# Depthwise steps behind the last softmax: five in the preparation instead of ten, the others later

## The diff under test

In the preparation's last stretch, steps stand in five slots instead of ten; ScalarE copies and also shifts them, in four slots of their own, and VectorE has no shifts in the preparation. The forward part gets 20 steps and the mixing 32. The statistics of the first image pair come five slots sooner, the load of image 2 goes to the forward part, and so does the load of weight tile 2. The stores of the band wait for each half by itself.

```diff
--- before.py
+++ after.py
@@ -91,8 +91,8 @@
 RIMMED = [_s + PERIOD + 1 for _s in START]
 CONV_AT = (7, 11, 13, 14)
 COPY_AT = (3, 6, 9, 12, 14)
-SHIFT_FROM = START[-1] + 23
-LAST_CONV_AT = (17, 23, 24, 25, 26, 27, 28, 29, 30, 31)
+LAST_COPY_AT = (18, 19, 21, 22)
+LAST_CONV_AT = (17, 24, 25, 26, 27)
 
 
 def order_steps():
@@ -138,8 +138,8 @@
 SP_AT = {37: ["band_out"], 38: ["bands_in"]}
 LAST_AT = {26: 25, 27: 26, 28: 26, 29: 27, 30: 27, 31: 27, 32: 28, 35: 28, 36: 29, 37: 30, 38: 31, 39: 32}
 DENSE_AT = 14
-PAIR_AT = START[-1] + 28
-IMAGE_AT = {START[-1] + 11: 0, START[-1] + 20: 1, START[-1] + 31: 2}
+PAIR_AT = START[-1] + 23
+IMAGE_AT = {START[-1] + 11: 0, START[-1] + 20: 1}
 UNITS = HW // P
 QTR = P // 4
 CG = C // QTR
@@ -148,7 +148,7 @@
 QCG = CG // T
 CHUNK = TURNS // T
 
-COPY_AHEAD, EXPAND_AHEAD, AHEAD = 2, 2, 3
+EXPAND_AHEAD, AHEAD = 2, 3
 
 
 def plan_copies():
@@ -157,16 +157,14 @@
     for s, n in enumerate(SLOT_STEP):
         if n is not None:
             copied, done = max(copied, n + 1), n
-        if s >= SHIFT_FROM:
-            copied = max(copied, done + COPY_AHEAD + 1)
-        elif s > PERIOD and s % PERIOD in COPY_AT:
+        if s - START[-1] in LAST_COPY_AT if s >= START[-1] + PERIOD else s > PERIOD and s % PERIOD in COPY_AT:
             copied = max(copied, min(copied + 1, done + XR + 1))
         plan.append(copied)
     return plan
 
 
 COPIED = plan_copies()
-ACT_SHIFTS = COPIED[SHIFT_FROM - 1]
+ACT_SHIFTS = COPIED[-1]
 
 
 def x_ring():
@@ -181,9 +179,9 @@
 
 
 
-PLACES = [("pair", 0), ("pair", 0), ("pair", 0), ("mean", 0), ("var", 0), ("rows", 0, 4), ("rows", 0, 11),
-          ("columns", 0, 1), ("columns", 0, 6), ("pair", 1), ("pair", 1), ("pair", 1), ("mean", 1), ("var", 1), ("rows", 1, 7),
-          ("columns", 1, 2), ("columns", 1, 7), ("after", 1)]
+PLACES = ([("rows", 0, 3), ("rows", 0, 7), ("rows", 0, 11), ("rows", 0, 15)]
+          + [("columns", 0, 2), ("columns", 0, 5), ("columns", 0, 8), ("columns", 0, 10)] + [("pair", 1)] * 5
+          + [("mean", 1), ("var", 1), ("rows", 1, 7), ("columns", 1, 2), ("columns", 1, 7), ("after", 1), ("after", 1)])
 FORWARD_STEPS = len(PLACES)
 
 HALFK = H // 2 + 1
@@ -651,10 +649,10 @@
             known, done = [-1], [-1]
 
             def band_out(b):
-                sp.wait_ge(p_band, TPAIRS * JW * (b + 1))
                 rows = P if b < OWN else BLOCK_PAIRS // TPAIRS + 1
                 dst = conv.band[b, 0:BROWS * PAIRN * WIN].rearrange("(r p t w) -> t p r w", r=BROWS, t=TPAIRS, w=WIN)
                 for t in range(TPAIRS):
+                    sp.wait_ge(p_band, TPAIRS * JW * b + JW * (t + 1))
                     sp.dma_start(dst[t, 0:rows], bandw[0:rows, t].rearrange("p j c u q -> p (j c) (u q)")
                                  ).then_inc(conv.band_stored, 16)
 
@@ -765,7 +763,7 @@
                 b_in, q_in = divmod(T * b + q + XSLOTS, T)
                 if b_in < IMGS:
                     load_x(act, b_in, q_in)
-                elif b == IMGS - 1 and q:
+                elif b == IMGS - 1 and q in (1, 2):
                     spectral.load_weights(act, q - 1)
 
             def normalise(b):
@@ -809,8 +807,7 @@
 
             def both_copies(m):
                 conv.copy(act, m)
-                if m < ACT_SHIFTS:
-                    conv.shift_by_act(act, m)
+                conv.shift_by_act(act, m)
 
             for s, n in enumerate(SLOT_STEP):
                 if s == DENSE_AT:
@@ -825,7 +822,7 @@
                     conv.upto("copy", n, both_copies)
                     conv.evacuate(act, n)
                 conv.upto("copy", COPIED[s] - 1, both_copies)
-                if s == PAIR_AT + 4:
+                if s == PAIR_AT + 2:
                     pair.take_root(act, 0)
 
         @block.vector
@@ -1018,7 +1015,6 @@
                 pieces[f"half_turn{q}"] = lambda b, q=q: turn(b, q, half)
                 pieces[f"rest_turn{q}"] = lambda b, q=q: turn(b, q, rest)
 
-            conv.next["shift"] = ACT_SHIFTS
             for s in range(len(SLOT_STEP)):
                 if s == 4:
                     dve.wait_ge(heads_in, NHEAD)
@@ -1026,12 +1022,11 @@
                     dve.wait_ge(consts_in, NCONST)
                 for piece, b in pieces_at(s, DVE_AT, pieces):
                     piece(b)
-                conv.upto("shift", COPIED[s] - 1, lambda m: conv.shift(dve, m))
                 if s == PAIR_AT:
                     pair.stats(dve, spectral, 0)
+                if s == PAIR_AT + 1:
+                    pair.deviation(dve, pair_ps, 0)
                 if s == PAIR_AT + 2:
-                    pair.deviation(dve, pair_ps, 0)
-                if s == PAIR_AT + 4:
                     pair.variance(dve, pair_ps, 0)
             pair.normalise(dve, spectral, 0)
 
@@ -1171,7 +1166,7 @@
                     piece(b)
                 if s == PAIR_AT + 1:
                     pair.group_mean(pe, pair_ps, 0)
-                if s == PAIR_AT + 3:
+                if s == PAIR_AT + 2:
                     pair.group_var(pe, pair_ps, 0)
                 if n is not None:
                     conv.products(pe, n, 0)
@@ -1216,12 +1211,16 @@
                     conv.upto("load", n + XLATE, lambda m: conv.load(sp, m))
                     conv.store(sp, n)
                     conv.upto("bands", (n + 1) // GSTEPS + BR - 1, lambda g: conv.load_bands(sp, g))
-                    if n + 1 == BLOCK_DONE[-1]:
-                        spectral.load_image(sp, conv, IMGS - 1)
-
+                    for i in range(IMGS - 2, IMGS):
+                        if n + 1 == BLOCK_DONE[i]:
+                            spectral.load_image(sp, conv, i)
+
+            conv.upto("load", EARLY + XLATE - 1, lambda m: conv.load(sp, m))
             for b in range(PAIRS):
                 for place in ("pair", "mean", "var"):
                     steps(place, b)
+                if b:
+                    spectral.load_weights(sp, 2)
                 for i in range(NH):
                     steps("rows", b, i)
                 sp.wait_ge(h_done, NH * (b + 1))
@@ -1245,6 +1244,8 @@
                 for n in steps_at(*place):
                     conv.upto("shift", n + AHEAD, lambda m: conv.shift(dve, m))
 
+            conv.next["shift"] = ACT_SHIFTS
+            conv.upto("shift", EARLY + AHEAD - 1, lambda m: conv.shift(dve, m))
             for b in range(PAIRS):
                 shifts("pair", b)
                 if b:
@@ -1267,6 +1268,7 @@
                     conv.upto("copy", n + AHEAD, lambda m: conv.copy(act, m))
                     conv.evacuate(act, n)
 
+            conv.upto("copy", EARLY + AHEAD - 1, lambda m: conv.copy(act, m))
             for b in range(PAIRS):
                 steps("pair", b)
                 steps("mean", b)
```

## What the kernel has to compute

```python
def _L0_conv_ref(x, K_w, K_b, conv0_w, conv0_b, ln_w, ln_b, conv1_w, conv1_b):    # x is _gn(x)
    key = einsum('bchw,oc->bohw', x, K_w) + K_b            # 49 logits for each pixel
    key = softmax(key over pixels)
    filters = einsum('bcn,bnk->bck', query, key)           # a 7x7 filter for each channel
    filters = relu(layernorm(conv0_w @ filters + conv0_b) * ln_w + ln_b)
    filters = conv1_w @ filters + conv1_b
    return depthwise_conv_7x7(x, filters)

def _L1_conv_ref(x, weights1, weights2):                   # x is _gn(x)
    x_ft = fft2(x)
    out1 = einsum('bixy,ioxy->boxy', x_ft[:, :64], w1)
    out2 = einsum('bixy,ioxy->boxy', x_ft[:, -64:], w2)
    return real(ifft2(concat(out1, zeros, out2)))

x = x + _L0_conv_ref(_gn(x), ...)      # (16, 512, 64, 64), float32
x = x + _L1_conv_ref(_gn(x), ...)
```

## Baseline

| | before |
|---|---|
| time, median of 3 | 886.74 us (886.65 to 889.81) |
| the profiled execution: its own time | 887.58 us |
| its span, slowest core (6) | 885.8 us (cores 858.1 to 885.8) |
| granted clock, cores 0 to 3 | 0.815 to 0.827 |
| granted clock, cores 4 to 7 | 0.744 to 0.764 |
| busy share PE, DVE, ACT, POOL | 70%, 46%, 37%, 32% |
| DMA | 184.48 MB, mean 208 GB/s |
| DMA issue sizes | step input 315.0 KB, step store 256.0 KB, bands of four steps 512.0 KB, weights 2048.0 KB |

### Its profile

The page is one execution under the profiler, slowest core; times in us unless marked ns, Lnnn a source line. Parts: engine busy times, 40 slices in busy tenths (PEclk is TensorE's granted clock), DMA queues, the critical chain, the costliest instruction groups (busy, mean ns, idle before and its releaser), DMA issues. The chain is left out here.

```text
span 885.8 us, 22832 instructions; the slowest of 8 cores (858.1 to 885.8 us)
## 1 busy us (share of the span) xinstructions
PE 618.9 (70%) x10066; PEld 435.6 (49%) x10066; DVE 408.6 (46%) x778; ACT 326.6 (37%) x435; POOL 282.3 (32%) x429
## 2 busy tenths in 40 slices
PE   0388889599979995254489395677787667666745
PEld 0137738565865694142266183454444444445545
DVE  2688679358856840432451522333233233332226
ACT  0004532005412652424586565333353353333100
POOL 0001121102302322344696365335444464541000
PEclk9986676757666777556688676777676798889878
DMA  7872801922183466504667756999999999999659
GB/s 228 252 208 70 312 1 25 292 113 81 52 266 93 103 169 222 154 27 104 133 161 200 263 168 203 274 307 328 314 320 309 310 297 332 316 346 322 244 117 293
DMA packets 105306, 184.48 MB, mean 208 GB/s; under 512 B 48568, under 2 KB 66744, under 8 KB 102136
## 3 DMA queue, kind: packets, MB, share of 16 engines
q1 hardware_dynamic: 79288, 83.12, 35.1%
q10 hardware_dynamic: 25920, 99.91, 33.4%
HBM read 152.33 MB, written 30.68 MB: 207 GB/s over the span
## 5 line engine op out<-in xcount | busy, mean ns | idle before, releaser
L375 PE MATMUL conv_ps<-xs,ws 128*32 128x256 f32 x2048 | 170.0, 488 | 35.7 <-issue 15.4
L302 POOL TENSOR_TENSOR xs<-xs,edge_rows 128x448 f32<-128x448 f32 x64 | 61.8, 966 | 407.5 <-DVE xs L349 232.9
L349 DVE COPY xs<-xs 64x2496 f32<-64x2496 f32 x52 | 83.2, 1602 | 198.6 <-ACT xs L330 198.4
L330 ACT COPY xs<-xs 32x2512 f32<-32x2512 f32 x64 | 146.3, 2287 | 44.3 <-DMA xs<-in_x_steps 21.5
L375 PEld LDWEIGHTS conv_ps<-xs,ws 128*32 128x32 f32 x2048 | 75.9, 135 | 116.5 <-issue 75.1
L1554 PE MATMUL m_ps<-xt,xr 128*32 128x64 f32 x4224 | 85.1, 243 | 46.5 <-issue 45.2
L1554 PEld LDWEIGHTS m_ps<-xt,xr 128*32 128x32 f32 x4224 | 77.3, 125 | 58.4 <-issue 55.5
L321 POOL TENSOR_TENSOR ws<-bands,ch_mask 128x256 f32<-128x256 f32 x128 | 95.1, 764 | 16.6 <-DMA bands<-band 16.6
L849 DVE BATCH_NORM_STATS2 stats<-xt 128x6 f32<-128x512 f32 x128 | 78.1, 678 | 38.6 <-DMA xt<-in_x_pix 38.6
L1093 PE MATMUL z_ps<-xt,kws 32*64 32x512 f32 x1024 | 80.2, 775 | 6.6 <-DVE kws L886 6.6
L341 ACT ACTIVATE stage<-conv_ps,cbias 128x256 f32<-128x256 f32 x128 | 53.5, 470 | 67.1 <-PE conv_ps L375 66.1
(11 more groups left out here) (138 smaller groups left out, 655.2 us busy)
## 6 DMA issues: line engine op xcount, KB each, us to landing
xt<-in_wts ACTq DMA_DIRECT2D x31, 2048.0 KB, 16.2
xt<-in_x_pix ACTq DMA_DIRECT2D x11, 2048.0 KB, 14.6
xs<-in_x_steps SPq DMA_DIRECT2D x64, 315.0 KB, 7.3
y_rest<-stage SPq DMA_DIRECT2D x48, 256.0 KB, 8.4
xt<-in_x_pix SPq DMA_DIRECT2D x5, 2048.0 KB, 16.9
bands<-band SPq DMA_DIRECT2D x16, 512.0 KB, 7.5
spec<-xh SPq DMA_DIRECT2D x2, 2112.0 KB, 12.0
y_blk<-stage SPq DMA_DIRECT2D x16, 256.0 KB, 3.8
```

The lines of the kernel that those rows point to most:

```text
L302: self.nc.gpsimd.tensor_tensor(rows, rows, self.edge_rows[:].unsqueeze(3).broadcast_to([P, PAIRQ, 2, WO - 4]), ALU.add).then_inc(self.rimm ...
L330: self.nc.scalar.copy(self.xs[X_AT[n]][QP:2 * QP, :, 0:ERUN - 1], self.xs[X_AT[n]][0:QP, :, 1:ERUN]).then_inc(self.copied, 1)
L349: self.nc.vector.tensor_copy(self.xs[X_AT[n]][2 * QP:4 * QP, :, 0:ERUN - 3], self.xs[X_AT[n]][0:2 * QP, :, 2:ERUN - 1]).then_inc(self.shif ...
L375: ins = self.nc.tensor.matmul(self.ps[n % 2][QP * q:QP * (q + 1), part], lhs, rhs, start=s == 0, stop=s == 1)
```

## A guess before measuring

The prediction took a serial chain, not an engine, to bound the kernel where the change acts. Preparation -50, forward part +3 and mixing +7 gave -40, or -36 with 4 us for contention: 850 us expected, range 833 to 870.

## Timing with the edit

Change in run time: -2.8%.

The changed kernel takes 863.1 us (median of 4 runs, 856.55 to 864.65) against 886.69 us; the ratio is 0.972 (95% interval 0.968 to 0.976), so 23.6 us or 2.7% less. The profiled execution took 862.18 us.

The account below looks back on a forecast made before the run.

Parts of the forecast that it names:

- The main cause: Preparation's last stretch: bound by a serial chain, not an engine; norm operations queue behind late-loaded steps, VectorE standing 15.7 us.
- The first term: Softmax to image rows: preparation ends near 375, 50 us sooner; the 21 us stretch ahead of the image rows also goes.
- the wait ahead of the second pair: Forward part: the last image's later load and two more steps ahead of the second pair give back some 9 us.
- The small terms: Give-backs: 12 us between first pair's rows and columns, 3 for one step behind, 7 in the mixing.
- Four more steps between the first pair's rows and columns: Forward part: these steps give back some 12 us.
- One step behind the second pair: Forward part: one step behind gives back 3 us.
- Three more steps in the mixing: Mixing: 2.2 us each, 7 in all, at 317 GB/s with the DMA engines full.
- the 4 added for contention: Whole sum: 4 us more for contention of stores and image loads, turning -40 into -36.
- the forward part before as 122 us: Forward part: 122 us before the change, staying near 125 after it, so +3 in the sum.

## Looking back

### Why the prediction had the direction and most of the size

The prediction said 850 us (833 to 870) for a measured 863.1: a gain of 36 forecast, 23.6 measured.

**The main cause was named rightly.** In the kernel before, a layer norm of a few small operations ran interleaved with depthwise steps on five in-order queues, and these steps' inputs were not loaded yet. On core 6 the input of one landed at 356.7 us; VectorE stood 15.7 us before its shift with the norm's operation behind it, and TensorE 16.3 us. The change takes five steps out, has the rest loaded and, ahead of the norm, copied and shifted; from the softmax's sum to the first image row it takes 61.3 us instead of 131.7. With this schedule alone, the weight tile and the band's stores as before, the kernel took 0.973 of the time, the whole change 0.972. So the schedule is the cause, not the weight tile or the split wait. The load of image 2, which moved with the steps, has no run of its own; in the kernel before (core 6) SyncE issues it from 417.6 to 423.2 us, 41 us behind the start of the last dense product, and VectorE is still normalising the first pair until 425.1, so it held neither the norm nor, on that core, the end of the preparation.

**It was not one queue, and each part counts.** The runs give the stretch from sum to first image row in steps: 131.7 us before; 117.7 with ten steps but every shift on ScalarE (total ratio 0.985); 76.8 with five steps and VectorE free, but the last two not copied ahead (0.991); 61.3 with the copies ahead. Moving the shifts off VectorE wins 14 us and moves a wait to ScalarE (21.4 us on a root of 0.2 us); taking five steps out, with the first pair's statistics sooner, wins some 41 more, and copying ahead another 15.5. The totals don't follow in this order. With only the shifts moved to ScalarE, the kernel gains 1.5%, over half of what the whole change gains, for 14 us. With the steps taken out but not copied ahead it gains only 0.9%, for 55 us, because the later steps cost time in the forward part and the mixing.

**The first term was right.** The prediction had the end of the preparation 50 us sooner and the 21 us ahead of the image rows gone, 71 in all; measured 70.4, from the softmax's sum to the first image row. Most of it (48.8) lies behind the dense product, not ahead of it (21.2). In the kernel before, the filling and storing of the last band, the last image's steps and the first pair's statistics all stood behind the late steps too.

**The term that was mis-sized: the wait ahead of the second pair.** The prediction gave 9 us for the later last image and two more steps ahead of the second pair. It measured 24.9 (28.6 us before, 53.5 after). The wait has two parts, told apart by where the second pair's statistics start on VectorE. From the end of the first pair's columns to these statistics the median core takes 13.8 us before and 38.7 after; from there to the image rows both take 14.8.

The larger part is the two steps. The prediction had counted their products, and not where they stand: VectorE must finish their shifts before the second pair's statistics, the shifts wait for ScalarE's copies, and these for inputs that SyncE issues only at 436 to 443 us, behind the last image's load and a spectrum store of 2112 KB. Here are SyncE's issues (core 4 of after) and ScalarE's copies that wait:

```profile
422.29 0.37 SPq L258 DMA_DIRECT2D y_blk<-stage  x1
422.76 0.55 SPq L276 DMA_DIRECT2D bands<-band  x1
427.13 3.70 SPq L403 DMA_DIRECT2D xt<-y_blk  x2
430.89 5.25 SPq L1231 DMA_DIRECT2D spec<-xh  x1
436.18 0.44 SPq L251 DMA_DIRECT2D xs<-in_x_steps  x1
```

```profile
419.12 2.28 ACT L328 COPY xs<-xs 32x2512 f32<-32x2512 f32 x1 [7.72 <-DMA xs<-in_x_steps]
421.42 0.84 ACT L339 ACTIVATE stage<-conv_ps,cbias 128x256 f32<-128x256 f32 x2
...
444.80 2.28 ACT L328 COPY xs<-xs 32x2512 f32<-32x2512 f32 x1 [13.02 <-DMA xs<-in_x_steps]
```

The image took at most 9.8 us from issue to landing, so it was there by 438; the statistics began at 451.8. With two of the five steps moved between the second pair's rows, and nothing else changed, the wait fell by 13.7 us to 39.8 and the kernel to 851.56 us (0.964 of before; the forecast was 0.959).

The rest, 39.8 us against 28.6 before, is the image. With the two steps moved, the statistics start 24.8 us behind the columns' end, and on all eight cores it is the image's landing that releases them. Its load is issued 10.9 to 16.8 us behind the columns' end in this kernel and the changed one, and 11.7 to 14.2 us ahead of it in the kernel before:

```profile
466.52 6.96 SPq L405 DMA_DIRECT2D xt<-y_blk  x2
```

(core 6 of before, whose columns end at 479.3). The load needs the last step of the image's block stored. In the changed kernel TensorE has that step's product ready by 414.4 us, but ScalarE evacuates it only at 421.4, behind a copy that waits 7.7 us for a later step's input (above; 3.5 to 8.2 us on the eight cores). No run takes this wait out by itself. So the image alone costs 11 us, more than the 9 given for it and the two steps together. Both parts are the fault that the change removes in the preparation, put back at another place; the prediction saw it in the one and not in the other. The Trainium skill (DMA: Bandwidth & Descriptors, "Anatomy of one DMA — SWDGE (gpsimd) path") says that DMA engines do not wait on semaphores and that any such wait happens on the issuing sequencer; the trace agrees, as the store leaves SyncE at 422.29 us, when ScalarE's evacuation has just ended, and what stands behind it in the queue leaves only then.

**The small terms.** Four more steps between the first pair's rows and columns: 12 forecast, 9.9 measured. One step behind the second pair: 3, and 3.1 measured. Three more steps in the mixing: 7, and 6.9 measured, as the DMA engines stay full there; that it fits so closely is partly luck, as the mixing with its 29 steps took 3.5 us less in the kernel with only the shifts moved than in the kernel before. This is the window of core 4 after the change (busy us of PE, PEld, DVE, ACT, POOL; clock, DMA share, GB/s):

```profile
600.00:650.00 50.00, 34.19 (x796) 20.41 (x788) 17.03 (x23) 22.84 (x25) 23.01 (x30) 0.83 1.01 309
```

TensorE's granted clock is 0.83 there (0.68 on core 6 before the change) and its busy time 34.2 us (36.7 before), while the rate is 309 GB/s (317 before): the mixing does not hang on TensorE's clock. Core 3 of the kernel before, in the same execution as core 6, had a clock of 0.86 and 307 GB/s in this window. The Trainium skill (DMA: Bandwidth & Descriptors, "Where 436 GB/s comes from") puts the limit of the HBM side at about 358 GB/s for a core; the 309 and 317 measured lie below it, in a stretch of loads and stores mixed. The weight tile moved into the forward part made no difference there (53.5 us with it, 54.6 without, for the wait ahead of the second pair). The forecast was 13.1 us too low; the 15.9 us missing in that wait, less the 4 added for contention, are nearly all of it. The prediction also gave the forward part before as 122 us; from the end of the preparation to the mixing's first step it is 125.1 on core 6 (425.55 to 550.67 us). The sum uses only the difference, +3, and is not touched by that.

**What stays open.** How much of the image's lateness goes away when ScalarE evacuates the block's last step ahead of the waiting copy, and whether the spectrum store beside the image's load costs anything, has no run of its own.

### What to carry to other kernels

Work that fills gaps of a latency-bound chain is free only if it can't wait itself: before a filler is put ahead of a chain's small operation, ask on every in-order queue that both share whether its input is loaded and its copies are made. Moving the blocked instruction to another engine wins part and moves the wait; taking the unready work out, and preparing the rest ahead, removes it. When fillers move, cost the place that they move to by the same question, not by their busy time, and ask it also of the evacuation and store that a later load needs.

### What the runs showed of the hardware that was not expected

A step's copy and shift on ScalarE cost 4.6 us of busy time, but as fillers between the norm's operations two steps cost 15.5 us, and their products stood 11.2 us apart for 3.6 us of product each: the time around four engines, not an engine's. SyncE's queue can also stand for long on few bytes, as its timeline in the kernel before (core 6) shows:

```profile
324.91 19.43 SPq L658 DMA_DIRECT2D band<-bandw  x2
...
403.03 4.56 SPq L658 DMA_DIRECT2D band<-bandw  x2
```

These are the same two stores of 34 KB for two images. The first pair of issues took 19.4 us while the DMA engines were full (share 0.99 from 320 to 340 us), the second 4.6 us (share 0.44 from 400 to 420). All input loads of the next steps stood behind them.
